# B and C rows of the scan reach the partitions another way: GpSimd for early tokens, TensorE and memory for late ones

## The diff under test

The early slots of B and C are copied by small transfers to partitions 0, 32, 64 and 96 of free buffers, four states at a time, behind four of the last weight loads of the front. GpSimd broadcasts each row from there to 128 partitions, 32 instructions in the front, and multiplies one small tile behind them. In the scan block six states of the late slots are spread by TensorE into six PSUM banks; VectorE copies three and ScalarE three. The late slots of the other ten states are stored and loaded back with a broadcast at the start of the scan block. The products of TensorE at the front's end whose results nothing reads go from four to two. `c_bc` for steps 0 to 15 and `b_bc` hold the same values as before.

```diff
 SILU_TEXT = {11: (0, 1, 2), 12: (3, 4), 13: (5,), 14: (6,)}
 S4_ROOT_AFTER, S4_TRANSPOSE_AFTER, S4_COPY_AFTER = 10, 12, 13
 MS_EARLY_AT, SQUARES_EARLY_AT, ROOTS_EARLY_AT, RMS_EARLY_BEFORE, BC_EARLY_AFTER = 4, 2, 4, 6, 11
-WARM_PRODUCTS = 4
-BC_FRONT, BC_ACT = 5, 12
+WARM_PRODUCTS = 2
+STAGED, BC_DVE, BC_PE = 4, 3, 6
+BC_FROM = (6, 8, 12)
 CST_S4 = 6
 LATE_SLOTS = HS + PAD
 BC_LATE = LATE_SLOTS + PAD
...
 GROUPS = (range(0, 5), range(5, 9), range(9, 14), range(14, DC))
 SPACING, COPY_AFTER = (2, 2, 1), (2, 2, 1)
 O_UNITS = ((0, 0), (0, 1), (None, 2), (1, 0), (1, 1))
-BC_FROM = (0, 1, 2, 4, 6, 8, 12)
 RING_W = 3
...
     return t.rearrange("p (x t) -> p x t", x=2)
-def load_bc(eng, a, keep, first, last):
-    rows, slots = halves_of(a["bc_scr"]), slice(BC_LATE, WARM)
-    for g in range(first, last):
-        lo, hi = BC_FROM[g], (*BC_FROM[1:], N)[g]
-        for x in range(2):
-            eng.dma_start(keep["b_bc"][:, lo:hi, WARM * x + BC_LATE:WARM * x + WARM], rows[lo:hi, x, slots].partition_broadcast(P)).then_inc(keep["bc_ld"][g], DMA)
-        eng.dma_start(keep["c_bc"][:, lo:hi, slots], rows[N + lo:N + hi, 1, slots].partition_broadcast(P)).then_inc(keep["bc_ld"][g], DMA)
+def stage_bc(eng, b_rows, c_rows, stage, g, done):
+    n = slice(STAGED * g, STAGED * g + STAGED)
+    for rows, to in ((b_rows, stage[0]), (c_rows, stage[1])):
+        eng.dma_start(to[0:P:P // STAGED, g], rows[n]).then_inc(done, DMA)
 def front_part(nc, a, sem, keep):
...
         mv = sb("mv", [P, TXT_TILES + 1, 4])
         SIZE = {EARLY: 2 * (WARM - LATE_SLOTS), LATE: 2 * LATE_SLOTS}
-        ssm, ssm_t, ssm_r = (room_r[0:RBC, 2 * TOK + TOK * x:2 * TOK + TOK * (x + 1)] for x in range(3))
+        ssm, ssm_t, ssm_r = (room_r[0:RBC, TOK * x:TOK * (x + 1)] for x in range(3))
+        EARLY_ROW = WARM - BC_LATE
+        stage = (room_r[:, 3 * TOK:3 * TOK + STAGED * 2 * EARLY_ROW].rearrange("p (g x t) -> p g x t", g=N // STAGED, x=2),
+                 swp0[:].rearrange("p h v -> p (h v)")[:, 0:STAGED * EARLY_ROW].rearrange("p (g t) -> p g t", g=N // STAGED))
         rms_w, warm_live, group = sb("rms_w", [RBC, 1]), sb("warm_live", [RBC, 1]), sb("group", [RBC, RBC])
         consts = sb("f_consts", [P, 2])
...
         u_conv = {kind: [sem(f"u_conv_{kind}{x}") for x in range(2)] for kind in (EARLY, LATE)}
         u_act = {kind: sem(f"u_act_{kind}") for kind in (EARLY, LATE)}
         CST = 12
+        st_ld, spread = sem("st_ld"), sem("spread")
         block = ctx.enter_context(nc.Block())
         lv = cst[:, 0:NV]
...
             for j in range(RING_W, 2 * DC):
                 load_wu(j)
-                if j == DC + BC_EARLY_AFTER:
-                    sp.wait_ge(ssm_ok, 1)
-                    sp.dma_start(halves_of(a["bc_scr"])[:, :, BC_LATE:], halves_of(ssmT[R:RBC, :])[:, :, BC_LATE:]).then_inc(keep["bc_st"], DMA)
+                g = j - DC - BC_EARLY_AFTER
+                if 0 <= g < N // STAGED:
+                    need(sp, ssm_ok, 1)
+                    stage_bc(sp, halves_of(ssmT[R:R + N])[:, :, BC_LATE:], ssmT[R + N:RBC, WARM + BC_LATE:], stage, g, st_ld)
                 for x in range(2):
                     if j == S4_AFTER[x] + RING_W:
                         store_s4(x)
                         load_s4(x)
-            sp.wait_ge(keep["bc_st"], DMA)
-            load_bc(sp, a, keep, 0, BC_FRONT)
         @block.scalar
         def _(act):
...
             link(pool.tensor_scalar(s["q2r"], s["mr"], -2.0, 1.0, ALU.mult, ALU.mult))
             link(pool.tensor_scalar(s["q2i"], s["mi"], -2.0, 1.0, ALU.mult, ALU.mult))
             pool.sem_inc(q_ok, 1)
+            pool.wait_ge(st_ld, DMA * 2 * N // STAGED)
+            for n in range(N):
+                g, q = divmod(n, STAGED)
+                for to, row in ((halves_of(keep["b_bc"][:, n]), stage[0]), (keep["c_bc"][:, n], stage[1])):
+                    pool.partition_broadcast(to[..., BC_LATE:], row[32 * q:32 * q + 1, g]).then_inc(spread, 1)
+            pool.wait_ge(spread, 2 * N)
+            tt("p0", br, br, ALU.mult)
         @block.vector
         def _(dve):
...
-        warm_decay = ps("warm_decay", [P, 512])[:, 0:WARM]
-        full_decay = [ps(f"full_decay{x}", [P, 512])[:, 0:FULL] for x in range(2)]
+        warm_bank = ps("warm_decay", [P, 512])
+        warm_decay = warm_bank[:, 0:WARM]
+        full_bank = [ps(f"full_decay{x}", [P, 512]) for x in range(2)]
+        full_decay = [bank[:, 0:FULL] for bank in full_bank]
         state_bank = [ps(f"state{x}", [P, 512]) for x in range(2)]
         state = [bank[:, 0:FULL] for bank in state_bank]
         dt_ps = ps("dt_ps", [P, 512])[:, 0:FULL]
...
         STEPS = DC * N
-        bc_mm, bc_cp, bc_cp_act = sem("bc_mm"), sem("bc_cp"), sem("bc_cp_act")
-        BC_RING = 4
-        bc_ps = lambda n: (y_bank, *state_bank, unit_ps)[n % BC_RING if n < BC_ACT else BC_RING - 1]
+        bc_mm, bc_cp, bc_cp_act, bc_st, bc_ld = sem("bc_mm"), sem("bc_cp"), sem("bc_cp_act"), sem("bc_st"), [sem(f"bc_ld{g}") for g in range(len(BC_FROM))]
+        bc_ps = (y_bank, *state_bank, *full_bank, warm_bank)
         late = slice(0, BC_LATE)
-        b_part = lambda n: (halves_of(b_bc[:, n])[:, :, late], halves_of(bc_ps(n)[:, 0:2 * BC_LATE]))
-        c_part = lambda n: (c_bc[:, n, late], bc_ps(n)[:, 2 * BC_LATE:3 * BC_LATE])
-        BC_COPY = {2 * x + 1: n for x, n in enumerate(range(BC_ACT, N))}
-        BC_SPREAD = {2 * x: n for x, n in enumerate(range(BC_ACT, N)) if x}
+        b_part = lambda n: (halves_of(b_bc[:, n])[:, :, late], halves_of(bc_ps[n][:, 0:2 * BC_LATE]))
+        c_part = lambda n: (c_bc[:, n, late], bc_ps[n][:, 2 * BC_LATE:3 * BC_LATE])
         SPANS_AT, GATE_AT = 10, N - 1
...
                              ).then_inc(wo_ld[x], DMA)
-            load_bc(sp, a, keep, BC_FRONT, len(BC_FROM))
+            rows = halves_of(a["bc_scr"])
+            sp.dma_start(rows[:, :, late], halves_of(ssmT[R:RBC, :])[:, :, late]).then_inc(bc_st, DMA)
             sp.dma_start(w_g[:, 0], a["w_g"][0]).then_inc(wg_ld[0], DMA)
+            sp.wait_ge(bc_st, DMA)
+            for g, lo in enumerate(BC_FROM):
+                hi = (*BC_FROM[1:], N)[g]
+                for x in range(2):
+                    sp.dma_start(b_bc[:, lo:hi, WARM * x:WARM * x + BC_LATE], rows[lo:hi, x, late].partition_broadcast(P)).then_inc(bc_ld[g], DMA)
+                sp.dma_start(c_bc[:, lo:hi, late], rows[N + lo:N + hi, 1, late].partition_broadcast(P)).then_inc(bc_ld[g], DMA)
             for c in range(1, DC):
                 if c >= 2:
                     sp.wait_ge(dl_mm, 2 * (c - 1))
...
             for part in ("x", "abs", "exp", "ln"):
                 for half in (FULL_SLOTS, WARM_SLOTS):
                     step_sizes(part, half, 0)
+            for n in range(BC_DVE, BC_PE):
+                copy_bc(n)
+            act.wait_ge(bc_cp_act, 2 * (BC_PE - BC_DVE))
             diagonal(0)
             factors(0)
             for c in range(DC):
...
                     k = N * c + n
                     if k + 1 < STEPS:
                         factors(k + 1)
-                    if k in BC_COPY:
-                        copy_bc(BC_COPY[k])
                     if c + 1 < DC:
                         for at, part in enumerate(("x", "abs", "exp", "ln")):
                             for half, order in ((FULL_SLOTS, (1, 2, 5, 7)), (WARM_SLOTS, (3, 4, 6, 8))):
...
                     k = N * c + n
                     if n == 0:
                         pool.wait_ge(du_ok, c + 1)
-                    if c == 0 and n in BC_FROM:
-                        pool.wait_ge(keep["bc_ld"][BC_FROM.index(n)], 3 * DMA)
                     many = 1 if k < 2 else 2
                     if many == 2 and n % 2:
                         continue
-                    if c == 0 and n < BC_ACT:
-                        pool.wait_ge(bc_cp, 2 * (n + many))
-                    elif c == 0:
-                        pool.wait_ge(bc_cp_act, 2 * (n + many - BC_ACT))
+                    if c == 0 and n < BC_PE:
+                        pool.wait_ge(bc_cp, 2 * min(n + many, BC_DVE))
+                        need(pool, bc_cp_act, 2 * (n + many - BC_DVE))
+                    elif c == 0 and n in BC_FROM:
+                        pool.wait_ge(bc_ld[BC_FROM.index(n)], 3 * DMA)
                     need(pool, scan_ok, k + many - RING_U)
                     pool.tensor_tensor(drive[:, k % RING_U:k % RING_U + many], du[:, c % 2].unsqueeze(1).broadcast_to([P, many, TOK]),
                                        b_bc[:, n:n + many], ALU.mult).then_inc(drive_ok, many)
...
                     dve.tensor_copy(to, values).then_inc(bc_cp, 1)
             dve.wait_ge(sc_set, 2)
-            for n in range(BC_ACT - 2):
+            for n in range(BC_DVE):
                 copy_bc(n)
             spans(0)
-            for n in range(BC_ACT - 2, BC_ACT):
-                copy_bc(n)
+            dve.wait_ge(bc_cp, 2 * BC_DVE)
             warm(0)
-            dve.wait_ge(bc_cp, 2 * BC_ACT)
```

(21 more changed lines are left out.)

## What the kernel has to compute

```python
ssm_p = u @ Wx.T
dt, Bm, Cm = jnp.split(ssm_p, [R, R + N], axis=-1)
dt, Bm, Cm = _rmsnorm(dt, dt_ln_w), _rmsnorm(Bm, b_ln_w), _rmsnorm(Cm, c_ln_w)
delta = jax.nn.softplus(dt @ Wdt.T + dt_bias)

def step(state, xs):
    d_t, B_t, C_t, u_t = xs
    dA = jnp.exp(d_t[..., None] * A)
    state = dA * state + (d_t * u_t)[..., None] * B_t[:, None, :]
    y_t = jnp.einsum('bdn,bn->bd', state, C_t)
    return (state, y_t)
```

## Baseline

| | |
|---|---|
| time, median of 3 runs | 742.91 us |
| time of the profiled execution | 739.01 us |
| its span, slowest core (core 5) | 737.2 us |
| spans of the 8 cores | 729.8 to 737.2 us |
| VectorE busy | 643.4 us (87%) |
| TensorE busy | 632.1 us (86%) |
| ScalarE busy | 410.1 us (56%) |
| GpSimd busy | 395.8 us (54%) |
| first instruction of the scan block on VectorE | 203.66 us |

### Its profile

One profiled execution on the slowest core, in us unless ns is written; L12 is line 12 of the kernel. 1 busy time (PEld: TensorE's weight loads), 2 busy tenths in 40 slices (PEclk: granted clock), 3 DMA queues, 4 the chain that ended last, 5 costly groups with the idle time before them and its releaser, 6 DMA issues. The chain is left out here.

```text
span 737.2 us, 8940 instructions; the slowest of 8 cores (729.8 to 737.2 us)
## 1 busy us (share of the span) xinstructions
PE 632.1 (86%) x2278; PEld 334.0 (45%) x2278; DVE 643.4 (87%) x1463; ACT 410.1 (56%) x882; POOL 395.8 (54%) x168
## 2 busy tenths in 40 slices
PE   2999989999878768879779889898889789997897
PEld 2734444479554334334334344354344345453543
DVE  5999998359579999999999999999999999996732
ACT  2740113224337777777678678678678668761210
POOL 0180000000038987977988888878878878861100
PEclk9999999999898898688899999899999789999999
DMA  8222322158780024000000020200002200005301
GB/s 247 78 78 79 94 58 85 58 145 232 141 186 8 31 86 146 31 32 0 31 31 1 31 79 11 87 32 1 30 18 85 101 1 29 1 1 176 128 29 43
DMA packets 24740, 50.87 MB, mean 69 GB/s; under 512 B 5104, under 2 KB 12720, under 8 KB 24304
## 3 DMA queue, kind: packets, MB, share of 16 engines
q1 hardware_dynamic: 23968, 47.72, 21.7%
q10 hardware_dynamic: 720, 2.58, 1.2%
HBM read 48.40 MB, written 1.88 MB: 68 GB/s over the span
## 5 line engine op out<-in xcount | busy, mean ns | idle before, releaser
L910 POOL TENSOR_TENSOR drive<-du,raw_bc 128x1280 f32<-128x1280 f32 (+1 forms) x129 | 340.9, 2660 | 197.6 <-DVE du L926 162.1
L943 DVE TENSOR_TENSOR_SCAN state<-full_decay,s,drive 128x320 f32<-128x320 f32 x256 | 226.3, 884 | 0.1
L834 ACT ACTIVATE warm_decay<-span,a_par 128x320 f32<-128x320 f32 x256 | 135.6, 530 | 109.4 <-DVE s4T L936 97.3
L1074 PE MATMUL y_ps<-prod,ident 128*128 128x320 f32 x256 | 107.6, 510 | 38.9 <-DVE prod L949 38.8
L836 ACT ACTIVATE full_decay<-span,a_par 128x320 f32<-128x320 f32 x256 | 131.3, 513 | 0.0
L936 DVE SCALAR_TENSOR_TENSOR s4T<-warm_decay,drive 128x320 f32<-128x320 f32 x256 | 122.0, 476 | 5.5 <-ACT warm_decay L834 4.2
L594 PE MATMUL u_ps<-xnT,w_place 128*128 128x512 f32 (+1 forms) x304 | 114.5, 537 | 1.3 <-ACT raw_bc L277 1.2
L1074 PEld LDWEIGHTS y_ps<-prod,ident 128*128 128x128 f32 x256 | 44.3, 203 | 104.9 <-DVE prod L949 88.9
L1008 PE MATMUL dt_ps<-xnT,w_g_sb 128*128 128x320 f32 x256 | 91.5, 439 | 0.0
L594 PEld LDWEIGHTS u_ps<-xnT,w_place 128*128 128x128 f32 x304 | 54.5, 199 | 57.9 <-issue 54.2
L1032 PE MATMUL unit_ps<-w_place,u_all 128*128 128x512 f32 (+1 forms) x168 | 72.9, 604 | 0.0
(11 more groups left out here) (240 smaller groups left out, 759.0 us busy)
## 6 DMA issues: line engine op xcount, KB each, us to landing
w_place<-in_w_u SPq DMA_DIRECT2D x32, 512.0 KB, 3.8
w_g_sb<-in_w_g SPq DMA_DIRECT2D x16, 512.0 KB, 3.6
w_place<-in_w_out SPq DMA_DIRECT2D x4, 1280.0 KB, 9.2
w_place<-in_w_out SPq DMA_DIRECT2D x3, 1024.0 KB, 6.0
w_place<-in_rows ACTq DMA_DIRECT2D x4, 512.0 KB, 9.1
w_a_sb<-in_w_a SPq DMA_DIRECT2D x1, 2048.0 KB, 12.2
w_b_sb<-in_w_b SPq DMA_DIRECT2D x1, 2048.0 KB, 18.4
raw_bc<-bc_scr SPq DMA_DIRECT2D x4, 372.0 KB, 9.2
```

The costliest lines, as they stand in the source:

```text
L834: act.activation(warm_decay, span[:, c % 2, rest], ACT.Exp, scale=a_par[:, k:k + 1]).then_inc(wexp_ok, 1)
L910: pool.tensor_tensor(drive[:, k % RING_U:k % RING_U + many], du[:, c % 2].unsqueeze(1).broadcast_to([P, many, TOK]), b_bc[:, n:n + many], ...
L943: dve.tensor_tensor_scan(state[k % 2], full_decay[k % 2], drive[:, k % RING_U, WARM:], s0[:, k % N:k % N + 1], ALU.mult, ALU.add).then_inc ...
L1074: pe.matmul(y_ps, ident[:], prod[k % RING_C], start=False, stop=(n == N - 1)).then_inc(sum_ok, 1)
```

## Measured

New time over old: 1.0056, so slower.

The change made the kernel slightly slower: 745.53 us (median of 20) against 742.19 us (median of 20), ratio 1.0056, interval 1.0032 to 1.008. 734.5 us had been forecast, with a range that ended at 742. The profiled execution took 748.1 us, with spans of 736.1 to 746.3 us over the cores; the slowest is core 4. The ratios compare undisturbed executions, while the medians are those of all executions, some of which a lower clock on one die made longer.

The account below looks back on a forecast made before the run. The prediction took VectorE to set the pace at the seam of front and scan. Its terms, 5.5 + 2.7 + 1.2 - 1.0 = 8.4 us off 742.9, gave about 734.5 us, range 730 to 742.

Parts of the forecast that it names:

- the price of GpSimd's work ahead of the opening: Front, before the scan block: staged rows and broadcasts from near 183 to at most about 201.6 us, giving back about 1 us.
- slow case: GpSimd's front twice the bound, ending near 220: scan opens 17 us late, about 753 us; slower by over 2%: chance 0.07.
- VectorE copies three states in place of ten ahead of the sum: Seam: copies end near 208.0, so the sum of the step sizes moves from 213.46 to about 208.0, 5.5 us won.
- Half of the unread products: Front's end, TensorE: half the eight instructions end near 200.3 instead of 203.33, below the last norm's end; 2.7 us won.
- ScalarE's copies between the steps: Scan: these copies go, and the gap of 1.23 us on a decay should go with them; 1.2 us won.
- The late rows through memory: Scan block: these rows have over 10 us before the seventh step needs them; nothing counted.
- That time at the seam reaches the end: Seam to end: VectorE runs nearly unbroken after the sum of the step sizes, so time won there should reach the end.
- The forecast's other terms: The gains beside GpSimd's 1.0 us loss: copies 5.5, unread products 2.7 and ScalarE's copies 1.2 us.

## Afterwards

### Why the prediction was wrong

Three times mark the seam of front and scan here. The scan block opens when all engines have finished the front. The sum of the step sizes is VectorE's first work behind its copies of B and C. The first warm sum is the first step of the scan.

**The main cause.** The forecast was 734.5 us, 8.4 us faster; measured was a ratio of 1.0056, some 4 us slower. Behind the 32 broadcasts GpSimd needs about 7 us before it starts an ordinary instruction again, which is read as a reload of its program code. The small multiply behind the broadcasts puts these 7 us into the front, where every engine waits for them. On core 4 the last norm ended at 205.06 us and the last broadcast at 205.42, the queue had MODIFY_POOL_CONFIG at 205.3 to 205.4, the multiply started at 212.43, after 7.01 us in which GpSimd waited for no one, and the scan block opened at 213.38. With that one multiply taken out and nothing else changed, MODIFY_POOL_CONFIG moved to the opening of the block, and the kernel took 740.96 us, ratio 0.9941 (0.992 to 0.9962) to the kernel before. So the place of the reload costs 1.15% or about 8.5 us (the intervals leave 6 to 11), twice what the change lost in all; in the traces the scan ended 9.0 us earlier.

**The step that failed: the price of GpSimd's work ahead of the opening, "gives back about 1 us".** The length of the broadcasts was right. The forecast bounded them by a drive's 2.1 ns per element to 18.6 us, from 183 to about 201.6; they ran from 187.21 to 205.42 us on core 4, 18.2 us, and over the cores' medians from 182.8 to 200.7. What it left out is what stands behind them. The diff shows a multiply whose result nothing reads, at the end of GpSimd's front, after instructions of another kind; the forecast had no term for it. It named "a change of its program code around them" only in its slow case, and there with 17 us and not as a part of the likely one. The opening of the block moved by 6.5 us to the later side (median), where 1.7 to the earlier side was forecast.

**VectorE copies three states in place of ten ahead of the sum: 5.5 us forecast, 2.4 to 3.4 measured.** With ten copies the sum of the step sizes came 9.8 us behind the opening; with three it came 6.4 to 7.4 us behind, and not 4.3. The forecast took TensorE's rate as it had been. But TensorE opened the block at a granted clock of 0.50, its lower level: the first pair of products took 1.40 us instead of 0.77, and the copies waited between their sources. On core 4 two unread products had not raised the clock at all; on four other cores it had been up for a while (0.81 to 0.93 over 4 us) and fell again in the wait for GpSimd. Where TensorE opened at the upper level and kept it, the sum came 4.29 us behind, as forecast: on three cores with ten unread products in the change's front, and on all eight with four and no multiply.

**Half of the unread products: 2.7 us forecast, 1.6 measured where it could show.** The step was taken as pure gain, by their end at 203.33 us against the last norm's end at 200.61, with half of the instructions at half of the time, 3.07 us. On core 4 of the change they took 3.62 us, at the lower clock level throughout. In the change it could not show behind the reload. In the kernel without the multiply, going from four products to two opened the block 1.6 us earlier (median), but five of eight cores then opened with a first pair of 1.40 us, and none with four. With four the sum came 1.2 us earlier in spite of the later opening; the times were equal, 0.994 against 0.9941, because the drive then waited for the reload. So these products bought a clock, and the forecast did not count it.

**ScalarE's copies between the steps: 1.2 us.** The gap at that step is gone: from the first warm sum to the sixth it takes 8.65 us on every core, and took 9.7 to 10.0 on six of the eight before. On the other two it took 8.7 before, with the same copies, so the copies alone did not make the gap; on core 5 before the change ScalarE's second such copy, at 224.97, had waited 0.60 us for TensorE. From the first warm sum to the end of the scan the medians are 450.5 us before and 450.4 after. VectorE still waits a few times for a decay of ScalarE later on (3.8 us against 4.2 on the slowest cores). Where the 1.2 us went was not tried, and stays open.

**The late rows through memory: nothing counted, and rightly.** Nothing waits for them in the change. They have little to spare: with the early rows put back through memory beside them, GpSimd waited 13.4 us for transfers in the first chunk of one core and the kernel was at 1.0046.

**That time at the seam reaches the end: right.** The first warm sum came 3.4 us later than before and the scan ended 4.2 us later. Without the multiply it was 3.5 and 4.9 us earlier. With broadcasts and multiply both left out, a kernel that leaves the early slots unfilled and only prices GpSimd's part, the ratio was 0.9898, 7.6 us faster by the median of before. The forecast's other terms add up to 9.4 us, so most of their gain, though not all of it, was there with GpSimd out of the way.

### What to carry to other kernels

Before an engine gets a new kind of instruction, ask what the switch to it and the switch back cost, and where in the program each falls: the first fell into 135 us of idle time here, and the second stood before a meeting of all engines. An instruction with an unread result can place such a cost or hold up a clock, so both adding and removing one needs a price. A wait that one engine causes has a second price if TensorE is idle through it: with seven unread products the clock had risen, and after 3.0 to 4.7 us of idle time the block's first pair took 1.20 to 1.40 us instead of 0.77.

### What the runs showed of the hardware

- A GpSimd broadcast from one partition to 128 took 0.68 to 0.85 us for 372 f32 elements and 0.50 to 0.64 us for 186, but for one of 1.42 (the change, core 4; every other core has an odd one too, of 1.42 or 1.59 us).
- From the last broadcast to the first ordinary instruction behind it GpSimd took 6.7 to 7.5 us while no transfer ran, with MODIFY_POOL_CONFIG at the start of that time. In the scan block, beside its first transfers, the first drive began 6.8 to 10.4 us behind MODIFY_POOL_CONFIG, which then stood at the opening (the kernel without the multiply, four products). That the transfers lengthen the reload is argued from their coincidence, not tested.
- VectorE's convolution taps, with two operands in SBUF, took 596 instead of 483 ns on core 2 while GpSimd broadcast beside them, and 578 to 654 ns over the cores. The Trainium skill, "SBUF — State Buffer", section "Who interferes with whom", says that a VectorE instruction with two inputs in SBUF contends with a GpSimd instruction that reads SBUF, as the second input comes through the shared read interface. The longer taps agree in direction; no run here counts the single blockings.
- With ten unread products, which ended at the upper clock level, the three cores that then idled for 2.6 to 2.9 us opened the block slow, and the five that idled for 0.3 to 1.5 us opened it at the upper level, two of which fell soon after (sum 5.8 us behind the opening).
